# Two 8-row chunks copied by TensorE, block-masked selection, and w2's last pieces placed inside tile 0

**Profiler page.** How to read it: one execution, slowest core, us unless ns; L and a number is a source line. 1 busy time by engine, 2 the same in 40 slices (tenths; PEclk the granted TensorE clock), 3 DMA queues, 4 the chain that set the end, 5 groups by cost and what they waited for, 6 DMA issues and landing times.

```text
span 322.4 us, 5091 instructions; the slowest of 8 cores (319.8 to 322.4 us)
## 1 busy us (share of the span) xinstructions
PE 309.8 (96%) x1350; PEld 232.1 (72%) x1350; DVE 263.8 (82%) x652; ACT 256.0 (79%) x926; POOL 225.6 (70%) x223
## 2 busy tenths in 40 slices
PE   8898899999999999999999999999999999999997
PEld 3576677776867766677777677776777777897874
DVE  2558979797797799789768997889978987967972
ACT  1359698895987987988889888998899888956861
POOL 6756778898888889887978798785545554314570
PEclk9999999999999999999999999999999999999999
DMA  6624221404102813300240023003200000000000
GB/s 173 226 69 84 51 54 25 118 4 105 38 3 69 271 32 91 94 3 5 63 124 5 2 68 119 6 2 109 72 2 1 1 2 0 0 2 1 1 0 2
DMA packets 13040, 16.90 MB, mean 52 GB/s; under 512 B 3479, under 2 KB 8889, under 8 KB 12883
## 3 DMA queue, kind: packets, MB, share of 16 engines
q1 hardware_dynamic: 10163, 15.89, 17.1%
q0 software_dynamic: 2848, 0.68, 2.7%
HBM read 15.31 MB, written 1.24 MB: 51 GB/s over the span
## 4 chain that ended last, share of the span: by engine, by line
PE 61%; ACT 13%; DVE 12%; issue 5%; DMA 4%; POOL 2%; SPq 1%; DVEq 0%
PE ps L880 16%; PE ps L884 14%; PE ps L881 13%; PE ps L782 10%; ACT ps L570 6%; ACT lanes L570 6%; DVE lanes L695 5%; DVE lanes L690 3%; DVE pair L602 2%; POOL emb L415 2%; DMA emb<-table,rows 2%; DMA fac<-fields 1%; PE ps L827 1%; PE ps L858 1%; PE ps L766 1%
## 5 line engine op out<-in xcount | busy, mean ns | idle before, releaser
L880 PE MATMUL ps<-w2h,x1h 128*128 128x512 f32 (+1 forms) x320 | 143.5, 449 | 5.2 <-DVE lanes L690 3.3
L570 ACT ACTIVATE ps<-ps,x 128x128 f32<-128x128 f32 x484 | 133.8, 392 | 17.0 <-PE ps L884 16.9
L884 PE MATMUL ps<-w2h,x1l 128*128 128x512 f32 (+1 forms) x320 | 124.4, 389 | 0.8 <-DVE x1l L633 0.7
L695 DVE SCALAR_TENSOR_TENSOR lanes<-ps,x,lanes 128x128 f32<-128x128 f32 x412 | 115.1, 340 | 11.7 <-PE ps L884 7.4
L881 PE MATMUL ps<-w2l,x1h 128*128 128x512 f32 (+1 forms) x320 | 123.7, 386 | 0.0
L415 POOL DMA_INDIRECT emb<-table,rows x89 | 98.7, 1109 | 26.5 <-PE ps L884 11.1
L570 ACT ACTIVATE lanes<-ps,x 128x128 f32<-128x128 f32 x352 | 102.8, 423 | 17.8 <-PE ps L884 17.2
L690 DVE TENSOR_TENSOR lanes<-ps,lanes 128x512 f32<-128x512 f32 x121 | 82.1, 682 | 21.3 <-ACT ps L570 20.6
L445 POOL TENSOR_TENSOR lanes<-lanes 128x512 f32<-128x512 f32 (+2 forms) x93 | 81.5, 876 | 8.9 <-DVE lanes L690 2.5
L880 PEld LDWEIGHTS ps<-w2h,x1h 128*128 128x128 f32 x320 | 60.2, 188 | 30.6 <-issue 9.9
L435 POOL TENSOR_TENSOR lanes<-lanes 128x512 f32<-128x512 f32 x32 | 43.2, 1351 | 49.9 <-DVE lanes L690 34.1
(11 more groups left out here) (55 smaller groups left out, 122.7 us busy)
## 6 DMA issues: line engine op xcount, KB each, us to landing
fac<-fields SPq DMA_DIRECT2D x25, 234.0 KB
fac<-fields SPq DMA_DIRECT2D x10, 175.5 KB
w2x<-w SPq DMA_DIRECT2D x3, 512.0 KB, 5.8
emb<-table,rows POOLq DMA_INDIRECT x89, 2.8
mlps<-mlp SPq DMA_DIRECT2D x1, 1410.0 KB, 8.9
fac<-fields SPq DMA_DIRECT2D x10, 117.0 KB
fields<-emb SPq DMA_DIRECT2D x15, 53.6 KB
w2x<-w SPq DMA_DIRECT2D x1, 580.5 KB, 7.5
```

What stands on the lines that cost most here:

```text
L570: scale = act.activation(to[:, at], bank[:, at], ACT.Copy, scale=x0[:, t, m:m + 1])
L695: fma = dve.scalar_tensor_tensor(out=to[:, at], in0=bank_at(t, n)[:, at], scalar=x0[:, t, m:m + 1], in1=to[:, at], op0=ALU.mult, op1=ALU.add)
L880: pe.matmul(dst, hi, w2h[:, w], start=True, stop=False)
L884: pe.matmul(dst, lo, w2h[:, w], start=False, stop=True).then_inc(bank_full, 1)
```

**Old kernel.**

| | value |
|---|---|
| time, median of 3 | 324.46 us (324.31 to 327.58) |
| profiled execution: its own time / its span | 324.3 us / 322.4 us |
| spans of the 8 cores | 319.8 to 322.4 us |
| granted TensorE clock, every core | 1.0 (2.4 GHz) |
| busy: TensorE, VectorE, ScalarE, GpSimd | 309.8, 263.8, 256.0, 225.6 us |
| chain that ended last, by engine | PE 61%, ACT 13%, DVE 12%, issue 5%, DMA 4% |

**Reference program.**

```python
# 39 tables, embedding width 16; ids is (2048, 39); everything is float32
e  = stack([tbl_f[ids[:, f]] for f in range(39)], axis=1)        # (2048, 39, 16)
x1 = relu(einsum('bhd,bmd,shm->bsd', e, e,  W1) + b1[None, :, None])   # W1 (128, 39, 39)
x2 = relu(einsum('bhd,bmd,shm->bsd', x1, e, W2) + b2[None, :, None])   # W2 (128, 128, 39)
z  = concatenate([x1.sum(-1), x2.sum(-1)], axis=-1)              # (2048, 256)
h  = concatenate([z, dense_ctx], axis=1)
h  = maximum(h @ W_top1 + b_top1, 0)                             # 512 wide
h  = maximum(h @ W_top2 + b_top2, 0)                             # 256 wide
y  = h @ W_top3                                                  # (2048, 1)
```

**Change tried.** The chunks become 8, 8, 16, 16, 24, 24 rows and then five of 32. The first two (`FIRST = 2`) get their shifted copies from TensorE, the second one inside tile 0, and chunk 2 is the first to go through DRAM. VectorE first writes the gathered rows into three column blocks with zeros outside each block's own partitions (`spread`), so that one selection matmul per group replaces three. Chunk 0 needs three gathers instead of six; four of the others are issued behind the first contraction (`AT_SUM`) instead of between the selections. W2's pieces are asked for in one early and four later loads (before: two and three), and the splits of the last two pieces stand in slots of tile 0, ahead of the banks that use them. The split of two W1 groups (`w1h`, `w1l`) moves from before tile 0 to tile 1. The warming matmuls on TensorE at the start go from nine to six.

```diff
@@ -50,11 +50,12 @@
 HALVES = [1, 4]
-WHOLE = 5
+WHOLE = 6
 TR = P // D
-CHUNK_ROWS = [2 * TR] * 3 + [3 * TR] * 2 + [4 * TR] * 5
+CHUNK_ROWS = [TR] * 2 + [2 * TR] * 2 + [3 * TR] * 2 + [4 * TR] * 5
+FIRST = 2
@@ -67,18 +68,18 @@
-AT_ONCE = 2
-AT_PICKS = (2, 3, 4)
+AT_ONCE = 1
+AT_SUM = 4
...
-MLP_AFTER = 5
+MLP_AFTER = 6
...
-    return min(GATHER0[NQ], GATHER0[1] + AT_ONCE + len(AT_PICKS) + sum(FIRST_PACE[:t]) + PACE * max(0, t - len(FIRST_PACE)))
+    return min(GATHER0[NQ], GATHER0[FIRST] + AT_ONCE + AT_SUM + sum(FIRST_PACE[:t]) + PACE * max(0, t - len(FIRST_PACE)))
@@ -134,8 +135,8 @@
 PIECES = 5
-EARLY_PIECES = 2
-NEXT_PIECES = 2
+EARLY_PIECES = 1
+NEXT_PIECES = 3
@@ -159,14 +160,17 @@
 EDGE_STEPS = 4
-LATE = {0: 8, 1: 8, 2: 8, 3: 8, 4: 4}
-LATE_PE = {0: 11, 1: 11, 2: 12, 3: 12, 4: 6}
+LATE = {0: 3, 2: 8, 3: 8, 4: 8, 5: 4}
+LATE_PE = {0: 4, 1: 1, 2: 11, 3: 12, 4: 12, 5: 6}
...
 TURN_X0_AT = 20
+SELECT_AT = 1
+HIGH_AT = {3: 1, 4: 2}
+LOW_W2_AT = {3: 1, 4: 4}
...
-WARM = 9
+WARM = 6
@@ -196,12 +200,19 @@
-        plan("turn_x0", *at(TURN_X0_AT), q + 1)
-        plan("keep_x0", *at(TURN_X0_AT + 1), q + 1)
-        TURN_AT[q + 1] = at(TURN_X0_AT)
+        turn = TURN_X0_AT if q + 1 >= FIRST else RELU_AT
+        plan("turn_x0", *at(turn), q + 1)
+        plan("keep_x0", *at(turn + 1), q + 1)
+        TURN_AT[q + 1] = at(turn)
...
+for q in range(1, FIRST):
+    plan("select", TILE0[q] - 1, SELECT_AT, q)
+    plan("keep_tiles", TILE0[q] - 1, SELECT_AT, q)
+for i in range(NEXT_PIECES, PIECES):
+    plan("high_w2", 0, HIGH_AT[i], i)
+    plan("low_w2", 0, LOW_W2_AT[i], i)
...
@@ -366,35 +379,34 @@
-                start = ((q - 1) * 2 * M + START[g]) * WIDE
+                start = ((q - FIRST) * 2 * M + START[g]) * WIDE
...
             sp.dma_start(idx[:, :], ids).then_inc(idx_in, 16)
-            sp.dma_start(shifts[:, :, :], selections).then_inc(shifts_in, 16)
+            sp.dma_start(shifts[:, :], selections).then_inc(shifts_in, 16)
...
-            for c in range(GATHERS[0] - 2):
-                sp.wait_ge(first_gathered[c], 16)
+            sp.wait_ge(first_gathered[0], 16)
...
                 load_w2(i)
-            for q in range(1, NQ):
+            for q in range(FIRST, NQ):
...
-                sp.wait_ge(gathered[q - 1], 16 * GATHERS[q])
+                sp.wait_ge(gathered[q - FIRST], 16 * GATHERS[q])
...
                     third = emb[j * M:(j + 1) * M, GATHER0[q] * D:GATHER0[q + 1] * D]
-                    sp.dma_start(fields[q - 1, :, j * each:(j + 1) * each].rearrange("(c i) n -> i c n", c=2),
+                    sp.dma_start(fields[q - FIRST, :, j * each:(j + 1) * each].rearrange("(c i) n -> i c n", c=2),
...
                 wait(sp, x0_turned, q - 1)
-                own = fields[q - 1, 0:M, 0:cols(q)]
+                own = fields[q - FIRST, 0:M, 0:cols(q)]
...
@@ -451,19 +463,17 @@
-            c = GATHER0[1] + AT_ONCE
+            c = GATHER0[FIRST] + AT_ONCE
             gather(0, c)
-            for i, g in enumerate(AT_PICKS):
-                pool.wait_ge(picked, g)
-                gather(c + i, c + i + 1)
             pool.wait_ge(x1_sum, 1)
+            gather(c, c + AT_SUM)
...
                     while c < c1 and (c - c0) * NB // (c1 - c0) == n:
-                        if c >= GATHER0[2] and (c > c0 or n > 0) and t < NT:
+                        if c >= GATHER0[FIRST + 1] and (c > c0 or n > 0) and t < NT:
...
@@ -532,6 +542,11 @@
+            def keep_tiles(q):
+
+                act.wait_ge(picked, q * GROUPS + GROUPS - 1)
+                act.copy(fac[:, q, 0:GROUPS - 1, 0:P], ps[0:KR, X1, :].rearrange("p (g n) -> p g n", g=GROUPS - 1)).then_inc(kept, 1)
@@ -541,22 +556,21 @@
                 keep_tile(g)
+            relu_x1(0)
+            keep_x0(0)
...
                 high_w2(i)
-            relu_x1(0)
-            keep_x0(0)
-            for i in range(NEXT_PIECES, PIECES):
-                high_w2(i)
-
-            act.wait_ge(w1_sum, 1)
-            for h, e in enumerate(HALVES):
-                act.copy(w1h[:, h, :], w1c[:, e, :]).then_inc(w1_high, 1)
...
                 kind = KIND[t]
+                if t == 1:
+                    act.wait_ge(w1_sum, 1)
+                    for h, e in enumerate(HALVES):
+                        act.copy(w1h[:, h, :], w1c[:, e, :]).then_inc(w1_high, 1)
@@ -569,6 +583,10 @@
                         scale.then_inc(scaled, 1)
+                    for i in due("keep_tiles", t, n):
+                        keep_tiles(i)
+                    for i in due("high_w2", t, n):
+                        high_w2(i)
@@ -609,19 +627,34 @@
-            def multiply_first(e):
+            def multiply_first(q, e):
                 f, g = EDGES[e]
-                n = cols(0)
-                if g < KEPT:
-                    dve.wait_ge(kept, g + 1)
-                    later = fac[:, 0, g, 0:n]
+                n = cols(q)
+                if e == 0:
+                    wait(dve, x1_sum, q)
+                if q > 0 and e == 0:
+                    dve.wait_ge(kept, KEPT + 1)
+                if g < (GROUPS - 1 if q else KEPT):
+                    if q == 0:
+                        dve.wait_ge(kept, g + 1)
+                    later = fac[:, q, g, 0:n]
                 else:
-                    dve.wait_ge(kept, KEPT)
-                    dve.wait_ge(picked, g + 1)
-                    later = ps[0:KR, g, 0:n]
-                dve.tensor_tensor(pair[:, e, 0:n], later, fac[:, 0, f, 0:n], ALU.mult).then_inc(pair_set, 1)
+                    if q == 0:
+                        dve.wait_ge(kept, KEPT)
+                    dve.wait_ge(picked, q * GROUPS + g + 1)
+                    later = ps[0:KR, g, 0:n] if q == 0 else ps[0:KR, MLP, P:2 * P]
+                dve.tensor_tensor(pair[:, e, 0:n], later, fac[:, q, f, 0:n], ALU.mult).then_inc(pair_set, 1)
+
+            def spread(q):
+
+                for c in range(GATHER0[q], GATHER0[q + 1]):
+                    dve.wait_ge(first_gathered[c], 16)
+                rows = emb[:, GATHER0[q] * D:GATHER0[q + 1] * D]
+                own = shifts[:, 2 * M:2 * M + PER]
+                dve.tensor_tensor(emb2[:, q, :, :], rows.unsqueeze(1).broadcast_to([KR, PER, GATHERS[q] * D]),
+                                  own.unsqueeze(2).broadcast_to([KR, PER, GATHERS[q] * D]), ALU.mult).then_inc(masked, 1)
@@ -652,28 +685,24 @@
             for g in range(GROUPS):
-                window = shifts[:, :, START[g]:START[g] + M]
+                window = shifts[:, START[g]:START[g] + M]
                 shifted = bass.AP(window.tensor, window.offset, [*window.ap, [STEP[g], PER]])
-                dve.tensor_copy(pick[:, g, :, :].rearrange("p j (i k) -> p j i k", k=PER), shifted).then_inc(pick_set, 1)
+                dve.tensor_copy(pick[:, g, :].rearrange("p (i k) -> p i k", k=PER), shifted).then_inc(pick_set, 1)
...
             dve.tensor_tensor(w1c[:, :, :], w1c[:, :, :], w1t[:, :, :], ALU.add).then_inc(w1_sum, 1)
+            spread(0)
+            for e in range(KT):
+                multiply_first(0, e)
...
                 low_w2(i)
-            for e in range(KT):
-                multiply_first(e)
+            spread(1)
+            split_x1(0)
...
                 low_w2(i)
-            split_x1(0)
-            for i in range(NEXT_PIECES, PIECES):
-                low_w2(i)
-
-            for h, e in enumerate(HALVES):
-                dve.wait_ge(w1_high, h + 1)
-                dve.tensor_tensor(w1l[:, h, :], w1c[:, e, :], w1h[:, h, :].bitcast(F32), ALU.subtract).then_inc(w1_low, 1)
@@ -715,10 +744,20 @@
                             add_bank(t, bank, lane)
+                    for i in due("low_w2", t, n):
+                        low_w2(i)
+                    if t == 1 and n == 0:
+                        for h, e in enumerate(HALVES):
+                            dve.wait_ge(w1_high, h + 1)
+                            dve.tensor_tensor(w1l[:, h, :], w1c[:, e, :], w1h[:, h, :].bitcast(F32),
+                                              ALU.subtract).then_inc(w1_low, 1)
...
                     for i, e in due("multiply", t, n):
-                        multiply(i, e)
+                        if i < FIRST:
+                            multiply_first(i, e)
+                        else:
+                            multiply(i, e)
@@ -752,15 +791,28 @@
+            def select(q):
+
+                pe.wait_ge(masked, q + 1)
+                wait(pe, x1_set, q)
+                wait(pe, x0_set, q)
+                for g in range(GROUPS):
+                    to = ps[0:KR, g, 0:P] if q == 0 else ps[0:KR, X1, g * P:(g + 1) * P] if g < GROUPS - 1 else ps[0:KR, MLP, P:2 * P]
+                    mine = emb2[:, q, :, :].rearrange("p j n -> p (j n)")[:, 0:P]
+                    pe.matmul(to, pick[:, g, :], mine, start=True, stop=True).then_inc(picked, 1)
...
                     pe.wait_ge(kept, 1)
+                elif q < FIRST:
+                    pe.wait_ge(kept, KEPT + q)
```

(38 more changed lines are left out.)

**After the run.** Run time went up by 1.4%.

| | before | after |
|---|---|---|
| time, median (all runs) | 324.38 us (323.89 to 327.58) | 329.28 us (329.10 to 329.46) |
| ratio, 95% interval | | 1.0136 [1.0093, 1.0179] |
| profiled execution: own time / slowest core's span | 324.3 / 322.4 us | 329.45 / 327.6 us |
| median span of the 8 cores | 320.4 us | 325.7 us |

The kernel is 4.9 us slower; 323.1 us was forecast, with 325.2 us as the upper end.

What follows compares the result with a forecast made beforehand. The bound was taken as the chain from first selection and contraction through gathers and DRAM to tile 2. Tile 2 starting 1.1 us earlier plus 0.3 us for tile 0's lead gave 324.5 - 1.4 = 323.1 us, range 320.8 to 325.2.

Steps and rivals of the forecast that it cites:

- The first chunk gets through selection and contraction much sooner.: Before tile 0: first contraction ends at 13.3 us instead of 19.5, so tile 0 starts near 14.5 instead of 20.1.
- The gathers of the next chunk land at 21.2 us and its load near 30.9 us, 1.1 us sooner than before.: Chunk 2's path through DRAM: five gathers behind the first contraction land at 21.2 instead of 22.3, load 9.6 us later.
- VectorE reaches tile 1's first slot at about 28.5 us and waits there.: Tile 1's start: VectorE, after two w2 low halves and chunk 1's products, arrives about 28.5 us and awaits the load.
- The second chunk's products only move into tile 0.: Tile 0: chunk 1's products move in; some 5 of the 6 us won go into the wait and fuller tile 0.
- The work behind the load is as long as before.: From chunk 2's load to tile 2: work about as long as before, so tile 2 starts 1.1 us earlier.
- The rival: VectorE and ScalarE, loaded in tile 0, reach tile 1's first slot after 33 us: 326.0 us; slower by over 1% 0.08.

**Why the prediction was wrong.**

The main cause of the 4.9 us: tile 0 was started 5 us sooner (TensorE's first matmul of it at 15.0 instead of 20.1 us on the slowest core), but tile 0 and what tile 1 needs from it take so much longer that tile 2 starts later. From tile 0's first matmul to the low half of x1 that tile 2 waits for, it takes 28.0 to 31.9 us on the eight cores, before 19.9 to 21.3 us. VectorE reaches the first product of the chunk that tile 2 needs at 33.9 us instead of 30.1 (medians of eight cores), and tile 2's low half comes at 44.5 instead of 39.7 us; from there to the end both kernels take about 281 us. It is mostly not the clock: with TensorE kept busy through its idle stretches, so that seven of eight cores never left 2.4 GHz, the kernel took 328.07 us instead of 329.28, and tile 2's low half still came at 43.6 to 44.7 us on those seven. By that run the lower clock is about 1.2 us of the 4.9. That share is rough, as the intervals of the two times overlap, and the fillers may cost something themselves. The rest, some 3.7 us, is the lag of ScalarE and VectorE, by the rows of the traces: in the stretch just named VectorE has some 4 us more work than before (22.0 to 22.6 us busy instead of 18.3 to 19.1 us), since one more split of w2 and the second chunk's masking, products and low half now lie in it, and some 5 us more of waiting.

Point by point:

- *The first chunk gets through selection and contraction much sooner.* Right, and its size nearly so: selection at 10.9 (forecast 10.5), end of the contraction at 14.1 (13.3), first matmul of tile 0 at 15.0 us (14.5). The five selection matmuls were not narrow, as the forecast called them (128 columns, where each of the fifteen before had 96), but they took 1.3 us together instead of 3.3 us.
- *The gathers of the next chunk land at 21.2 us and its load near 30.9 us, 1.1 us sooner than before.* Mis-sized. The contraction ended 0.8 us later than assumed, the gathers behind it took up to 1.79 us each instead of 1.0, and the last landed at 23.2 us, 0.8 us later than before. In the kernel after it mattered on one core alone (a wait of 0.65 us), as VectorE came later still on the others. It is a second limit close below the first: when the splits of w2's pieces 2 to 4 were left out, VectorE arrived sooner and on five of the eight cores waited 0.45 to 2.16 us for that load.
- *VectorE reaches tile 1's first slot at about 28.5 us and waits there.* This is the step that failed. On the slowest core it got there at 36.2 us (a W1 half first, the product at 36.66), with no wait for the load. The forecast added up VectorE's own work and took it for granted that the work would find its inputs. It didn't: on the slowest core VectorE waited 3.0 us for chunk 1's last gather, which took 7.04 us to land beside 2.0 MB of w2 (in the kernel before, where it was issued at 10.60 us with w2's last pieces not yet asked for, 2.47 us), then 1.9 us each for a cast and for a bank of ScalarE. The wait for the gather isn't the whole of it: four of the eight cores had none, and tile 2's low half still came at 43.4 to 45.2 us there. And ScalarE wasn't in the sum at all. With the clock full it waited 1.9 us for w2's third piece, whose cast stands ahead of the first bank in its program, and worked from 18.4 to 27.1 us nearly without a pause. Before, tile 0 began at 20.1 us on the slowest core, when all of w2 had landed (the last piece at 18.4 us): its late start was the cover for that transfer.
- *The second chunk's products only move into tile 0.* They do, but into a place where they are on the path. Tile 1 was part of chunk 0, the first, before and needed nothing new. Now it is chunk 1 and needs its own selection, copies, products, contraction and relu, all inside tile 0. On every core TensorE stood idle for 2.0 to 2.5 us in tile 0 (up to 24.8 to 29.3 us), waiting for one of chunk 1's products, with VectorE behind a split of w2 and a bank that ScalarE was late with.
- *The work behind the load is as long as before.* Nearly: 10.5 us from the first product to tile 2's low half instead of 9.6 (medians), 0.9 us of the loss.
- *TensorE's clock* was in no term of the sum. The profile of before had an idle time of 1.15 us and the clock at 1.00 throughout; in the kernel after, idle stretches of 1.5 to 2.8 us on TensorE were followed by the lower one on every core but not each time. It gave the slowest core of the profiled execution a clock of 0.984, and since the slowest of eight cores is what is timed, the spread between cores (323.8 to 327.6 us) counts in full.
- *The rival*, VectorE at tile 1's first slot only after 33 us, for 326.0 us: this is what happened, on the median core at 33.9 us, under-priced by 3.3 us. The clock (about 1.2 us) and the longer way from the first product to tile 2 (0.9 us) were missing from it; the rest of the 3.3 us is open.

How the 3.7 us divide between ScalarE's casts, the late inputs and chunk 1's own chain was not settled. What each single edit won was lost again behind it. Holding w2's later pieces until the gathers had landed took VectorE's wait away and gave ScalarE one of 4.07 us for w2 (329.43 us). Putting VectorE's masking behind the low half saved 1.4 us (327.84 us), but no gain of it shows beside a clock that was mostly kept up by fillers (328.44 us with the new order and one filler less, 328.07 us without it). Leaving out the splits of w2's last three pieces brought the first product 1.7 us nearer, 31.7 against 33.4 us, and the time stayed at 328.32 us (that run had the new order of VectorE too), for on its slowest core TensorE then idled at 30 to 35 us, waiting for the next chunk's product, and ran the five microseconds behind it at 1.2 GHz. That points to limits lying one under the other: work in tile 0, the trip through DRAM, and the clock after any idle stretch. A kernel with the chunks of before and the other parts of the change took 329.98 us, but there five gathers stood behind the first contraction, and VectorE waited 2.6 to 3.6 us for the load on seven of the eight cores, so it says nothing on the chunks. The share of chunk 1's own chain was argued from the rows, not tried.

The gather's 7.04 us against 2.47 us fits the Trainium skill ("DMA: Bandwidth & Descriptors", Queues, rings and completion order): each DMA engine takes turns between the queues it has work for, a packet at a time. By that, a small gather waits its turn beside a large load though it is in another queue. The run in which w2 was held back agrees: with one piece of w2 beside the gathers, the same gather took 4.62 us, and chunk 1's masking started at 14.98 us without a wait.

**What to carry to other kernels.**

A late start can be the cover of a transfer and of the work on what it brings. Before moving a stage forward, list for every engine, in its program order, what each instruction needs and when that lands; a sum of the busiest engine's own work is a lower bound, and here it was 5 us too low at the median core. A second chunk made inside the first tile turns slack into a chain through four engines. And price idle stretches of TensorE like those here (1.5 to 2.8 us) twice, once for the wait and once for the clock behind it, on the slowest of all cores.

**What the runs showed of the hardware.**

We had not expected the clock to fall in these stretches. In the kernel after, TensorE waited 2.76 us up to 18.47 and 2.05 us up to 29.27 us; the granted clock was 0.57 in 20 to 25 us and 0.66 in 30 to 35 us, though TensorE was busy for 5.00 and 4.96 us of these. On core 4 a wait of 1.53 us up to 17.06 us went with a clock of 0.70 in 15 to 20 us. But the length of the wait alone doesn't tell: on core 1 one of 2.50 us up to 26.23 us was followed by 1.00 from 25 to 35 us. With the same waits filled by three matmuls each the clock read 1.00 from 15 to 35 us on all eight cores. Cores of one execution differ: of the same kernel's eight cores one lost 0.5% of its clock and another 1.6%, 3.8 us apart in span.

A float32 product of VectorE with both inputs in SBUF (117x256) took 0.41 us as a rule, but one of seven took 2.23 us on core 0. It lies where GpSimd adds in SBUF. Rows of core 0 of after, in order of time:

```profile
33.65 1.29 POOL L447 TENSOR_TENSOR lanes<-lanes 128x512 f32<-128x512 f32 x1
34.30 3.43 DVE L620 TENSOR_TENSOR pair<-fac 117x256 f32<-117x256 f32 x3
...
36.15 1.29 POOL L457 TENSOR_TENSOR lanes<-lanes 128x512 f32<-128x512 f32 x1
```

Three products, which take 0.41 us each when undisturbed, fill 3.43 us, from inside GpSimd's first addition to just behind its second. In the kernel before one product was held up so (1.98 us on core 0). The Trainium skill ("SBUF — State Buffer", SBUF: two separate sides) has the rule: a VectorE operation with two SBUF inputs and a GpSimd operation that reads SBUF exclude each other for the whole instruction. The trace agrees. It was not tried by itself, but it fits part of the 0.9 us by which the stretch from the first product to tile 2 grew.
